# A vision-tower kernel whose scaled LoRA rows are halved in SBUF and turned by a transposing transfer

## What was changed

`hs` is halved before it is turned. ScalarE writes `hh[:, 0]` from `hs` right after it (float32 to float16, in SBUF), VectorE writes `hh[:, 1] = hs - hh[:, 0]` after the third gather sum, and a transposing transfer on SyncE's queue turns both into `hT`. TensorE's four transposes of `hs`, ScalarE's copy and VectorE's subtraction from PSUM go. The transfer of `foT` moves in SyncE's queue behind the copies of `kt`, and its producer, the low part of `fh`, moves on VectorE from the middle of the step to the place behind `wf_ready`. The fourth gather sum moves behind `pw`. The eight transposes of `x2n` move ahead of up-product chunk 1 (`ROW_AT` 2 to 1), and then 18 matmuls of the up product stand behind them in place of 12.

```diff
--- before.py
+++ after.py
@@ -625,6 +625,7 @@
         x2n = sb("x2n", [P, L])
         xT = sb("xT", [P, 2, 2, IC, P], F16)
         hs = sb("hs", [P, ER])
+        hh = sb("hh", [P, 2, ER], F16)
         hT = sb("hT", [P, 2, RC, P], F16)
         mean_of = sb("mean_of", [P, P])
         xsum = sb("xsum", [P, IC])
@@ -676,7 +677,7 @@
         names = ("row_sum mean1 row_squares stats1 rstd1 norm1 kept1 xn_ready fold_even even_folded fold_odd1 fold_odd fold_hi fold_lo fold_turned "
                  "f_done sq_done p_ready t2_done pT_hi pT_lo i_done o_copied corr_done vals_ready wexp_done "
                  "wf_ready acc0_done x2_ready stats2 rstd2 norm2 x2n_ready t3_done xT_hi xT_lo down_done sc_ready "
-                 "mean_done smax_done sexp_done coef_ready hs_ready h_tr hT_hi hT_lo base_done acc_done out_ready").split()
+                 "mean_done smax_done sexp_done coef_ready hs_ready h_hi h_lo h_turned base_done acc_done out_ready").split()
         S = {n: sem(n) for n in names}
         gathered = [sem(f"gathered{s}") for s in range(GATHERS)]
         may_gather = sem("may_gather")
@@ -736,7 +737,7 @@
                 gone_need = number(r, 2, u + 2)
                 init_need = number(r, 2, u + 3)
 
-                fold_need = number(r, 2, u + 4)
+                fold_need, h_need = number(r, 2, u + 4), number(r, 2, u + 1)
                 if has(r, u, 4):
 
                     if not isinstance(r, int) or 2 * r + u + 2 >= 0:
@@ -746,12 +747,12 @@
                 if has(r, u, -1):
                     sp.wait_ge(S["out_ready"], out_need)
                     sp.dma_start(out_rows[bass.ds(rowm, H), :], x2[:, tm]).then_inc(out_stored[tm], 16)
-                if has(r, u, 3):
-
-                    sp.wait_ge(S["fold_lo"], fold_need)
+                if has(r, u, 0):
+
+                    sp.wait_ge(S["h_lo"], h_need)
                     sp.sem_inc(source_ready, 1)
-                    sp.dma_start(foT[:, :, :, :].rearrange("p a c h -> p (a c) h"),
-                                 fh[:, :, :].rearrange("p a f -> p (a f)"), transpose=True).then_inc(S["fold_turned"], 16)
+                    sp.dma_start(hT[:, :, :, :].rearrange("p a c h -> p (a c) h"),
+                                 hh[:, :, :].rearrange("p a f -> p (a f)"), transpose=True).then_inc(S["h_turned"], 16)
                 if has(r, u, 3):
 
                     for copy in range(2):
@@ -760,6 +761,12 @@
                         else:
                             sp.wait_ge(k_loaded[t3], 16 * ((2 * r + u + 3) // 2 + 1))
                         sp.dma_start(copies[t3][copy], kt[:, t3]).then_inc(doubled[t3], 16)
+                if has(r, u, 3):
+
+                    sp.wait_ge(S["fold_lo"], fold_need)
+                    sp.sem_inc(source_ready, 1)
+                    sp.dma_start(foT[:, :, :, :].rearrange("p a c h -> p (a c) h"),
+                                 fh[:, :, :].rearrange("p a f -> p (a f)"), transpose=True).then_inc(S["fold_turned"], 16)
                 if has(r, u, 3):
 
                     if has(r, u, 2):
@@ -872,12 +879,16 @@
                     A(fh[:, 0], fo[:, :, :].rearrange("p a b -> p (a b)"), ACT.Copy).then_inc(S["fold_hi"], 1)
                 if has(r, u, 0):
 
-                    upto(act, "h_tr", r, u, -1)
+                    upto(act, "h_lo", r, u, -1)
                     upto(act, "coef_ready", r, u, 0)
                     upto(act, "down_done", r, u, 0)
                     for e in range(E):
                         last = A(hs[:, e * R:(e + 1) * R], hps[:, e * R:(e + 1) * R], ACT.Copy, scale=coef[:, e:e + 1])
                     last.then_inc(S["hs_ready"], 1)
+
+                    upto(act, "h_turned", r, u, -1, 16)
+                    upto(act, "hs_ready", r, u, 0)
+                    A(hh[:, 0], hs[:, :], ACT.Copy).then_inc(S["h_hi"], 1)
                 if has(r, u, 2):
 
                     upto(act, "p_ready", r, u, 1)
@@ -888,11 +899,6 @@
                     upto(act, "i_done", r, u, 1)
                     upto(act, "t2_done", r, u, 2)
                     A(pT[:, 0].rearrange("p c h -> p (c h)"), tr[:, 0], ACT.Copy).then_inc(S["pT_hi"], 1)
-                if has(r, u, 0):
-
-                    upto(act, "acc_done", r, u, -1)
-                    upto(act, "h_tr", r, u, 0)
-                    A(hT[:, 0].rearrange("p c h -> p (c h)"), tr[:, 1], ACT.Copy).then_inc(S["hT_hi"], 1)
                 if has(r, u, 2):
                     upto(act, "corr_done", r, u, 1)
                     upto(act, "i_done", r, u, 2)
@@ -1005,28 +1011,25 @@
                     ts(coef[:, :], ex8[:, :], soft[:, 3:4]).then_inc(S["coef_ready"], 1)
                 if has(r, u, 1):
                     upto(dve, "acc0_done", r, u, 1)
-                    for s in range(0, 4):
+                    for s in range(0, 3):
                         gather_sum(r, u, s)
+                if has(r, u, 0):
+                    upto(dve, "h_hi", r, u, 0)
+                    V.tensor_tensor(hh[:, 1], hs[:, :], hh[:, 0], ALU.subtract).then_inc(S["h_lo"], 1)
                 if has(r, u, 2):
 
                     upto(dve, "t2_done", r, u, 1)
                     upto(dve, "sq_done", r, u, 2)
                     V.tensor_tensor(pw[:, :], sq[:, 0], sq[:, 1], ALU.add).then_inc(S["p_ready"], 1)
                     V.tensor_copy(nk[:, :], n1[:, u % 2]).then_inc(S["kept1"], 1)
-                if has(r, u, 3):
-                    upto(dve, "fold_hi", r, u, 3)
-                    V.tensor_tensor(fh[:, 1], fo[:, :, :].rearrange("p a b -> p (a b)"), fh[:, 0], ALU.subtract)\
-                        .then_inc(S["fold_lo"], 1)
+                if has(r, u, 1):
+                    gather_sum(r, u, 3)
                 if has(r, u, 2):
                     upto(dve, "pT_hi", r, u, 2)
                     V.tensor_tensor(pT[:, 1].rearrange("p c h -> p (c h)"), tr[:, 0],
                                     pT[:, 0].rearrange("p c h -> p (c h)"), ALU.subtract).then_inc(S["pT_lo"], 1)
                 if has(r, u, 1):
                     gather_sum(r, u, 4)
-                if has(r, u, 0):
-                    upto(dve, "hT_hi", r, u, 0)
-                    V.tensor_tensor(hT[:, 1].rearrange("p c h -> p (c h)"), tr[:, 1],
-                                    hT[:, 0].rearrange("p c h -> p (c h)"), ALU.subtract).then_inc(S["hT_lo"], 1)
                 if has(r, u, 1):
                     dve.drain()
                     stats(x2[:, (u + 1) % 2], st2, mv2, c2, "stats2")
@@ -1071,6 +1074,10 @@
                     ts(wf[:, t, 3:4], e4[:, 3:4], rsum[:, 1:2], 1.0, ALU.mult, ALU.add)
                     V.tensor_copy(wf[:, t, 4:5], nk[:, 1:2])
                     dve.drain().then_inc(S["wf_ready"], 1)
+                if has(r, u, 3):
+                    upto(dve, "fold_hi", r, u, 3)
+                    V.tensor_tensor(fh[:, 1], fo[:, :, :].rearrange("p a b -> p (a b)"), fh[:, 0], ALU.subtract)\
+                        .then_inc(S["fold_lo"], 1)
                 if at(r, u, -3):
 
                     dve.wait_ge(down_hi, 1)
@@ -1171,8 +1178,6 @@
                     upto(pe, "p_ready", r, u, 2)
                     transposes(tr[:, 0], pw[:, :], 4).then_inc(S["t2_done"], 1)
                 if has(r, u, 0):
-                    upto(pe, "hs_ready", r, u, 0)
-                    transposes(tr[:, 1], hs[:, :], RC).then_inc(S["h_tr"], 1)
                     base(x, range(TURN_AT, BACK_AT))
                 if has(r, u, 2):
                     upto(pe, "sq_done", r, u, 2)
@@ -1185,18 +1190,18 @@
                 if has(r, u, 0):
                     if at(r, u, 0):
                         pe.wait_ge(up_lo, 1)
-                    upto(pe, "hT_lo", r, u, 0)
+                    upto(pe, "h_turned", r, u, 0, 16)
                     lora_up(range(0, ROW_AT))
                 if has(r, u, 1):
                     upto(pe, "x2n_ready", r, u, 1)
                     if has(r, u, 2):
                         upto(pe, "pT_lo", r, u, 2)
                     if has(r, u, 0):
-                        upto(pe, "hT_lo", r, u, 0)
+                        upto(pe, "xT_lo", r, u, 0, 2)
                     transposes(tr_flat, x2n[:, :], 8).then_inc(S["t3_done"], 1)
                 if has(r, u, 0):
                     lora_up(range(ROW_AT, RC)).then_inc(S["acc_done"], 1)
-            TURN_AT, BACK_AT, ROW_AT = 2, 4, 2
+            TURN_AT, BACK_AT, ROW_AT = 2, 4, 1
             steps(pe, step)
 
 
```

## The program it belongs to

```python
h = _L0_tok_ref(log_dt, Lambda, x, 1024)            # [64, 128, 1024], sums of exponentials
h = h + _L0_attn_ref(_layernorm(h))                 # autocorrelation, 6 best lags, weighted rolls
h = h + _L0_ffn_ref(_layernorm(h), W_org, lora_down, lora_up, lora_keys, Wq)

# _L0_ffn_ref, E, R = 8, 64
base = einsum('bsi,oi->bso', x, W_org)
coeffs = softmax(scores)                            # [b, 8], from the mean of the tile's rows
h = einsum('bsi,eir->bser', x, lora_down)
delta = einsum('be,bser,ero->bso', coeffs, h, lora_up)
return base + delta
```

## The kernel as it stood

| | |
|---|---|
| time, median of 3 runs | 2183.85 us (2181.75 to 2183.93) |
| profiled execution | 2181.88 us, span 2180.1 us |
| granted clock of TensorE | 0.969 over the span, 1.00 from 400 us on |
| PE, DVE, ACT, POOL busy | 86%, 77%, 53%, 29% |
| 400 to 2000 us: PE, DVE, ACT, POOL busy | 1514.69, 1244.47, 799.77, 519.72 us; DMA share 0.62 |
| one step of the loop | 28.58 us (the transposes of `pw` start at 1200.96 and 1229.54 us) |
| up product, 12 matmuls of 128x512 | 2.75 us |

### Profiler output for the unedited kernel

The page is one execution under the profiler, slowest core; times in us unless marked ns, Lnnn a source line. Parts: engine busy times, 40 slices in busy tenths (PEclk is TensorE's granted clock), DMA queues, the critical chain, the costliest instruction groups (busy, mean ns, idle before and its releaser), DMA issues.

```text
span 2180.1 us, 33425 instructions
## 1 busy us (share of the span) xinstructions
PE 1877.9 (86%) x10132; PEld 1064.8 (49%) x10132; DVE 1678.8 (77%) x3392; ACT 1149.3 (53%) x3291; POOL 622.1 (29%) x787
## 2 busy tenths in 40 slices
PE   0477624999999999999999999999999999999998
PEld 0355412555555555555555555555555555555554
DVE  8999738777777777877777777778777777777773
ACT  6799854455544544544555445445545554454432
POOL 3000033333333233333333332333333333333320
PEclk9988856999999999999999999999999999999999
DMA  5377775666666565666566665656666666665642
GB/s 216 88 221 229 213 240 160 202 200 210 211 197 195 191 205 197 209 212 199 198 209 212 197 196 191 203 199 207 212 201 197 208 212 198 195 196 199 200 158 78
DMA packets 253192, 428.37 MB, mean 196 GB/s; under 512 B 145392, under 2 KB 145776, under 8 KB 253040
## 3 DMA queue, kind: packets, MB, share of 16 engines
q1 hardware_dynamic: 207088, 260.29, 36.6%
q0 software_dynamic: 46080, 167.79, 24.1%
HBM read 260.25 MB, written 134.22 MB: 181 GB/s over the span
## 4 chain that ended last, share of the span: by engine, by line
PE 33%; DVE 28%; issue 13%; ACT 7%; DVEq 6%; DMA 1%; ACTq 0%; SPq 0%
PE acc L1115 23%; DVE part_sum L972 14%; ACT xT L930 6%; PE fe L1140 4%; DVE evn L994 4%; PE tr L1146 3%; DVE fo L999 2%; DVE xT L1089 2%; DVEq L996 2%; DVE pw L1014 2%; DVE x L984 2%; DVEq L990 2%; PE acc L1123 1%; PE hps L1108 1%; DVEq L1004 1%
## 5 line engine op out<-in xcount | busy, mean ns | idle before, releaser
L1115 PE MATMUL acc<-w,xT 128*128 128x512 f16 x3072 | 694.0, 379 | 0.0
L1115 PEld LDWEIGHTS acc<-w,xT 128*128 128x128 f16 x3072 | 300.4, 98 | 321.9
L831 POOL DMA_INDIRECT gb<-k_twice,lag x320 | 307.0, 959 | 187.0 <-DVEq L1059 107.9
L1123 PE MATMUL acc<-u,hT 128*128 128x512 f16 x1536 | 352.2, 379 | 0.0
L1108 PE MATMUL hps<-d,xT 128*128 128x512 f16 x1536 | 343.5, 380 | 0.0
L972 DVE SCALAR_TENSOR_TENSOR part_sum<-gb,wfac,part_sum 128x1024 f32<-128x1024 f32 x256 | 328.6, 1283 | 14.4
L817 POOL TENSOR_TENSOR n<-c,mhalf 128x1 f32<-128x1 f32 x64 | 36.6, 572 | 843.8 <-DVEq L962 843.8
L1089 DVE TENSOR_TENSOR xT<-tr,xT 128x512 f16<-128x512 f32 x128 | 88.5, 692 | 235.7 <-ACT xT L930 235.7
L930 ACT ACTIVATE xT<-tr 128x128 f16<-128x128 f32 x512 | 133.6, 293 | 212.1 <-issue 201.5
L1108 PEld LDWEIGHTS hps<-d,xT 128*128 128x128 f16 x1536 | 151.3, 101 | 167.7 <-issue 2.4
L1123 PEld LDWEIGHTS acc<-u,hT 128*128 128x128 f16 x1536 | 150.2, 98 | 167.1
(11 more groups left out here) (191 smaller groups left out, 2787.2 us busy)
## 6 DMA issues: line engine op xcount, KB each, us to landing
k_twice<-kt SPq DMA_DIRECT2D x128, 512.0 KB, 3.7
k_rows<-kst SPq DMA_DIRECT2D x64, 512.0 KB, 6.2
kt<-k_rows SPq DMA_DIRECT2D x64, 512.0 KB, 7.8
kb<-k_rows SPq DMA_DIRECT2D x64, 512.0 KB, 7.4
out<-x SPq DMA_DIRECT2D x64, 512.0 KB, 8.3
gb<-k_twice,lag POOLq DMA_INDIRECT x320, 6.5
wa<-in_w_re SPq DMA_DIRECT2D x16, 256.0 KB, 2.8
wb<-in_w_im SPq DMA_DIRECT2D x16, 256.0 KB, 3.0
```

The source lines that it names most:

```text
L831: G.indirect_dma_start(gb[:, s], None, twice[u % 2], bass.IndirectOffsetOnAxis(ap=lag[:, s:s + 1], axis=0)).then_inc(gathered[s], 16)
L1115: m = mm(acc[:, o], x[:, a, c], w16[:, b, c, o * 512:(o + 1) * 512], start=c == 0 and (a, b) == (0, 0), stop=False, skip_group_check=True)
L1123: m = mm(acc[:, o], hT[:, a, c], u16[:, b, c, o * 512:(o + 1) * 512], start=False, stop=c == RC - 1 and a == 1, skip_group_check=True)
```

## On the chip

The edit cost 20.5% of the run time.

The changed kernel takes 2631.88 us (2621.28 to 2639.53, four runs) against 2183.1 us before; the ratio is 1.205, with a 95% interval of 1.200 to 1.210. Over 64 steps that is 7.0 us a step.

What follows compares the result with a forecast made beforehand. TensorE was taken to bound the loop; 0.47 + 0.97 + 0.54 = 2.0 us a step, over some 60 steps 120 us, gave 2064 us at best. With a tenth of the gain given back: 2075 us, range 2058 to 2115 us.

Steps and rivals of the forecast that it cites:

- That TensorE bounds the loop, and what leaves its path: Whole loop: TensorE sets the 28.58 us step, and three things leaving its path save 2.0 us a step.
- the waits for `sc` and for `pw`: TensorE idle before the small matmul of `mean`, 0.97 us a step, and before the transposes of `pw`, 0.54 us; both go.
- its three terms: On TensorE each step: transposes of `hs` 0.47 us, wait for `sc` 0.97 us, wait for `pw` 0.54 us.
- That the turned `hs` is in time: Before the up product: some 8 us of room, and a larger transfer of the same kind lands in 4.3 us.
- That the late `foT` fits in about 8 us and gives back a tenth of the gain: Near the step's end, among gathers: about 8 us until the next forward transform; a tenth of the gain lost, giving 2075 us.
- The way to the other side that was named: Transposing transfers and gathers delay first gather sums or forward transform over 2 us a step: 2200 us; slower had chance 0.10.

## Afterwards

### Why the prediction was wrong

The prediction was 2075 us (2058 to 2115), faster; the kernel took 2631.88 us, 20.5% slower.

The main cause is the moved transfer of `foT`, the folded rows turned by a transposing transfer. A gather is an indirect transfer, issued from GpSimd, of 128 rolled rows of 4 KB. The transfer of `foT` is now issued 2.2 us after the first of the five gathers of the same step, and both hold each other up: `foT` lands in 16.1 us in place of 4.3 us, the gathers in 15.6 us in place of 6.5 us. TensorE then waits 7.2 us in each step for `foT`. With this move alone on the kernel before, it took 2676.9 us (one run); with this move alone taken out of the changed kernel, it took 2076.0 us. The kernels told below were run once each; the four runs of the changed kernel lie 18 us apart.

- **That TensorE bounds the loop, and what leaves its path: held.** The four transposes of `hs` and the waits for `sc` and for `pw` were put at 2.0 us a step. With the transfer of `foT` and the subtraction that feeds it back in their old places, the kernel is 107 us faster than before, 1.7 us a step. The wait for `sc` is gone there, and a wait of 0.34 us a step for `pw` is left (6.2 us in 18 times). It goes with the place of that subtraction, the low part of `fh`, which is then back in the middle of VectorE's step: with the subtraction early and the transfer behind the copies of `kt` it is 6.0 us in 18 times, and with the subtraction late no wait for `pw` is listed in any form of the changed kernel. With the late transfer made a plain copy, TensorE has no wait left in the 500 us that were looked at, and the kernel takes 2049.28 us, 134 us under the kernel before, or 2.1 us a step. So the sum of the gain came out, though its three terms were not measured one by one. That 2076.0 us is so near the forecast 2075 us is chance: the forecast gave a tenth of the gain back at a late `foT`, and there the transfer is early and the loss is the wait for `pw`.
- **That the turned `hs` is in time: held.** Its transfer lands in 3.5 us; in one step of the trace the up product wants it 11.8 us after the issue, and TensorE is never listed as waiting for it.
- **That the late `foT` fits in about 8 us and gives back a tenth of the gain: this step failed.** The room was as said (8.6 us in one step of the trace), but the time to landing was not: 14.9 us in that step. The 4.3 us of before come from a place in the step where the DMA engines had little else to do, and the meeting with the gathers was put at a tenth of 120 us. The full DMA share that was named for it (1.02) was no good measure either way. It was read at 1220 to 1222 us, when the plain copies of `kb`, `kt` and `out`, issued from 1218.04 us on, were in flight too; from 1214 to 1218 us, about where the late transfer now starts, it was 0.86 at 263 GB/s. And by bandwidth the transfer would have fitted: the same bytes, plain, in the same late place, land in 6.8 us. It is the form of the transfer that fails among gathers. Cut into 2048 plain pieces of 256 bytes it lands in 11.8 us and the kernel takes 2339.46 us; turned, it lands in 16.1 us, and for 4 us in the step looked at the full engines move 76 to 117 GB/s, where they moved 416 GB/s with a share of 1.02 before. So a part of the loss lies in the small pieces, and the rest in the turning.
- **The way to the other side that was named, 2200 us with a wait of over 2 us a step, was the right mechanism and far too small:** it had the transposing transfers and the gathers hold each other up, and any slower kernel was given a chance of 0.10. The wait is 7.2 us, and a second term was not in it. In 6.3 us of idle time TensorE's granted clock falls from 1.00 to 0.50, its lower level of 1.2 GHz, and the 24 matmuls of the forward transform take 4.27 us in place of 2.78 us. The terms close: 28.6 us a step before, less 2.0, plus 7.2 and 1.5, is 35.3 us; 14 such waits in 500 us are one step in 35.7 us.

With four of the five gathers cut to 16 of 128 rows, the late transposing transfer lands in 6.5 us and the kernel takes 2035.03 us, so the gathers are what it collides with, and not the plain copies issued behind it (that run also moved less beside it, and kept one whole gather). With the low part of `fh` early and the transfer behind the copies of `kt`, the kernel takes 2074.42 us: meeting those plain copies costs the transfer 1.5 us and the kernel nothing. So of the two moves, in SyncE's queue and on VectorE, it is the later subtraction that brings the transfer among the gathers.

The Trainium skill, in "DMA: Bandwidth & Descriptors", under "Rules for kernel authors", says of two transposing streams that they must be kept apart, and that "A transpose next to ordinary DMAs needs nothing". The runs here bear on the time alone, and in time it does not hold where the others are gathers. The Trainium skill says in "Advanced Engine Details and Errata", "X-Bar Transpose (TRN2)", that transposing DMAs are as fast as regular ones. Beside the gathers the runs differ from it: 16.1 us turned, 6.8 us plain.

What stays open is why the turned transfer slows the gathers too (15.6 us), where the same bytes in plain pieces of 256 bytes do not (7.3 us), and how much of it hangs on the gathers' issue from GpSimd and how much on their many rows: no run had plain copies of the gathers' size in their place.

### What to carry to other kernels

A transfer's time to landing holds for the traffic that it was measured beside. Before one is moved, list what is in flight at the new place and in what pieces, and do not count on a transposing transfer landing among gathers as it does alone. Here it paid to keep them apart, even at the price of an instruction of 1.2 us in the middle of VectorE's step, with 0.34 us of waiting on TensorE. When a change has several parts, ask of each on its own what it could cost: here the one that looked like tidying up lost 556 us, and the others won 107.

### What the runs showed of the hardware that was not expected

- A transposing transfer of half a megabyte and five indirect gathers of half a megabyte each, in flight together, all land in about 16 us, with a DMA share of 0.94 at 153 GB/s over 17 us, and 76 to 117 GB/s at a share of 1.15 to 1.26 in the worst 4 us. Kept apart they land in 4.3 and 6.5 us. The plain copies of `kb`, `kt` and `out`, issued behind the transposing transfer in the same queue, are late too: 16.4, 17.1 and 17.8 us in place of 7.4, 7.8 and 8.3 us.
- The same bytes among the same gathers land in 6.8 us as 128 plain rows and in 11.8 us as 2048 plain pieces, while the gathers take 8.5 and 7.3 us. The Trainium skill says, in "DMA: Bandwidth & Descriptors", "Queues, rings and completion order", that each DMA engine goes round between its queues packet by packet; a transfer of many small pieces beside one of 4 KB rows fits with that in direction.
- SyncE is held for different times by the issue of the same transposing transfer: 1.9 us before, 2.7 us in the changed kernel, beside the gathers, and 4.0 us right behind the copies of `kt` (medians). With four of the five gathers cut to 16 rows it is still 2.8 us, so in that run it did not hang on how much the gathers move.
